# Startup of a Perceiver block on one core: padded float32 rows for tiles 0 and 1, loads reordered, mask maximum split

## What was changed

The 257th rows of tiles 0 and 1 are loaded as float32 into partition 0 of a zeroed buffer (`cl_row`, in the space of `v_blk`) and multiplied with all 128 partitions; later tiles keep the pieces. The loads are put in another order and cut: contexts of tile 0 in two halves, then a first part of the weights, tokens, a first part of the bias rows, context 1 and the mask, and only then the wait for the stored pieces. The first two token tiles and the float32 rows are loaded from ScalarE's queue. The Gram matrices of tile 0 come ahead of the transpose of its tokens, and the filler matmuls (`keep_warm`) go from 14 and 16 to 13 and 3. ScalarE clears `k_blk` in 12 instructions, one in each of its steps 1 to 12, in place of GpSimd's 3. The mask maximum is taken in four parts at three places of step 3. The position keys and the attention bias move from step 2 to step 4.

```diff
...
-    ("xwq", D), ("xwk", D), ("xwv", D), ("xwo", D),
-    ("awq", D), ("awk", D), ("awv", D), ("awp", D), ("awo", D),
+    ("ident", P), ("xwq", D), ("xwk", D), ("xwv", D), ("blk128", P), ("blk32", 32),
     ("xbq", 1), ("xbk", 1), ("xbv", 1), ("abq", 1), ("abk", 1), ("abv", 1), ("u", 1), ("v", 1), ("gamma", 1), ("beta", 1),
-    ("pe", POS), ("ident", P), ("blk32", 32), ("blk128", P), ("head8", 8), ("ones4", 4),
-    ("batch_row", P), ("batch_tile", TILES), ("lower", EXPERTS * EXPERTS),
+    ("batch_row", P), ("batch_tile", TILES),
+    ("xwo", D), ("awq", D), ("awk", D), ("awv", D), ("awp", D), ("awo", D),
+    ("pe", POS), ("head8", 8), ("ones4", 4), ("lower", EXPERTS * EXPERTS),
...
-EARLY_X, MORE_X = 4, 8
+FIRST_COLS = WEIGHT_AT["xwo"][0]
+EARLY_X, MID_X, MORE_X = 2, 4, 8
+FIRST_ROWS = ROW_AT["ln_g"][0]
+ROW_TILES = 2
+MASK_PARTS = 4
+MASK_COLS = S * S2 // 4 // MASK_PARTS
...
+        cl_row = v_blk[:].rearrange("p s b g o -> p (s b g o)")[:, 0:ROW_TILES * BT * GW].rearrange("p (b n) -> p b n", n=GW)
...
+            def load_pieces(i, slot):
+                pieces = piece_scratch[:, BT * i:BT * i + BT, :].rearrange("k b n -> k (b n)")
+                sp.dma_start(clw[0:NP2, slot], pieces.unsqueeze(1).broadcast_to([PIECES, PIECES, BT * GW])).then_inc(last_rows_in[slot], 16)
+                sp.dma_start(clm[0:NP2, slot], pieces.unsqueeze(0).broadcast_to([PIECES, PIECES, BT * GW])).then_inc(last_rows_in[slot], 16)
+
+            def load_main(i, slot):
+                sp.dma_start(c_sb[:, slot, :, :, 0:D], ctx_main[bass.ds(i, 1)].rearrange("o p b c d -> (o p) b c d")).then_inc(ctx_in[slot], 16)
+
             sp.dma_start(cl_all[:], ctx_last).then_inc(last_in, 16)
-            sp.dma_start(x_all[:, 0:EARLY_X, :], x_tok[:, 0:EARLY_X, :]).then_inc(x_in, 16)
-            sp.dma_start(w_sb[:, 0:EARLY_COLS], weights[:, 0:EARLY_COLS]).then_inc(weights_in, 16)
+            sp.dma_start(c_sb[:, 0, 0:2, :, 0:D], ctx_main[0, :, 0:2]).then_inc(ctx_half_in, 16)
+            sp.dma_start(c_sb[:, 0, 2:BT, :, 0:D], ctx_main[0, :, 2:BT]).then_inc(ctx_in[0], 16)
+            sp.dma_start(w_sb[:, 0:FIRST_COLS], weights[:, 0:FIRST_COLS]).then_inc(weights_in, 16)
+            sp.dma_start(x_all[:, EARLY_X:MID_X, :], x_tok[:, EARLY_X:MID_X, :]).then_inc(mid_x_in, 16)
+            sp.dma_start(row_sb[:, 0:FIRST_ROWS], rows[0:FIRST_ROWS].partition_broadcast(P)).then_inc(first_rows_in, 16)
+            load_main(1, 1)
+            sp.dma_start(mask_sb[:].bitcast(mybir.dt.uint8), mask).then_inc(mask_in, 16)
 
             def load_context(i, slot, on):
-                if on(0):
-                    if is_step(i, 0):
-                        sp.wait_ge(piece_done, PIECES)
-                    if on(2):
+                if on(0) and i >= ROW_TILES:
+                    if is_step(i, ROW_TILES):
+                        sp.wait_ge(last_zeros_set, 2)
+                        sp.wait_ge(pieces_stored, 16)
+                    else:
                         sp.wait_ge(g_ps, 2 * i - 2)
-                    sp.dma_start(c_sb[:, slot, :, :, 0:D], ctx_main[bass.ds(i, 1)].rearrange("o p b c d -> (o p) b c d")).then_inc(ctx_in[slot], 16)
-                    if is_step(i, 0):
-                        sp.dma_start(row_sb[:], rows.partition_broadcast(P)).then_inc(rows_in, 16)
-                        sp.wait_ge(pieces_stored, 16)
-
-                    pieces = piece_scratch[:, bass.ds(i * BT, BT), :].rearrange("k b n -> k (b n)")
-                    sp.dma_start(clw[0:NP2, slot], pieces.unsqueeze(1).broadcast_to([PIECES, PIECES, BT * GW])).then_inc(ctx_in[slot], 16)
-                    sp.dma_start(clm[0:NP2, slot], pieces.unsqueeze(0).broadcast_to([PIECES, PIECES, BT * GW])).then_inc(ctx_in[slot], 16)
-                if is_step(i, 0):
-                    sp.dma_start(mask_sb[:].bitcast(mybir.dt.uint8), mask).then_inc(mask_in, 16)
-                if is_step(i, 1):
-                    sp.dma_start(x_all[:, EARLY_X:MORE_X, :], x_tok[:, EARLY_X:MORE_X, :]).then_inc(more_x_in, 16)
...
-            pool.memset(clw[:], 0.0).then_inc(ones_set, 1)
-            pool.memset(clm[:], 0.0).then_inc(ones_set, 1)
+            pool.memset(cl_row, 0.0).then_inc(row_zeros_set, 1)
             pool.memset(c_sb[:, :, :, :, D:GW], 1.0).then_inc(ones_set, 1)
+            pool.wait_ge(row_zeros_set, 1)
+            pool.memset(cl_row[0:1, :, D:GW], 1.0).then_inc(ones_set, 1)
             pool.memset(cl_piece[:, 0:1, D:GW], 1.0).then_inc(last_ones_set, 1)
             pool.memset(cl_piece[:, 1:PIECES, D:GW], 0.0).then_inc(last_ones_set, 1)
-            pool.memset(k_blk[:, 0], 0.0).then_inc(zeros_set, 1)
+            pool.memset(clw[:], 0.0).then_inc(last_zeros_set, 1)
+            pool.memset(clm[:], 0.0).then_inc(last_zeros_set, 1)
...
-                for g in range(1, KB):
-                    if is_step(i, g):
-                        pool.memset(k_blk[:, g], 0.0).then_inc(zeros_set, 1)
-                if is_step(i, KB):
-                    pool.memset(v_blk[:], 0.0).then_inc(zeros_set, 1)
-                if is_step(i, KB + 1):
-                    pool.wait_ge(zeros_set, KB + 1)
+                if is_step(i, 3):
+                    pool.wait_ge(g_ps, 2 * ROW_TILES)
+                    pool.memset(v_blk[:], 0.0).then_inc(values_cleared, 1)
...
+            act.dma_start(x_all[:, 0:EARLY_X, :], x_tok[:, 0:EARLY_X, :]).then_inc(x_in, 16)
+            act.wait_ge(row_zeros_set, 1)
+            act.dma_start(cl_row[0:1, :, 0:D], ctx_last[0:ROW_TILES * BT, :].unsqueeze(0)).then_inc(last_row_in, 16)
...
+                if on(1) and i <= KB * HG:
+                    g, h = (i - 1) // HG, (i - 1) % HG
+                    act.activation(k_blk[:, g, h, :].rearrange("p (k n) -> p k n", k=KT), calm[:].unsqueeze(1).broadcast_to([P, KT, P]), ACT.Copy).then_inc(keys_cleared, 1)
...
+            def mask_parts(first, last):
+
+                dve.wait_ge(mask_in, 16)
+                for q in range(first, last):
+                    dve.tensor_reduce(flag_part[:, q:q + 1], mask_sb[:, MASK_COLS * q:MASK_COLS * q + MASK_COLS].bitcast(mybir.dt.int32), AX, ALU.max).then_inc(part_set, 1)
...
+                if is_step(i, 3):
+                    mask_parts(0, 2)
...
+                    mask_parts(2, 3)
...
-                    mask_flags()
...
+                    mask_parts(3, MASK_PARTS)
+                    mask_flags()
+                if is_step(i, 4):
+                    attention_bias()
+                    position_keys()
...
-            keep_warm(6, 14)
-            pe.wait_ge(weights_in, 16)
+            keep_warm(6, 13)
             ident = W("ident")
-            mm(bank[7][:, 0:POS], W("awp"), W("pe"), start=True, stop=True).then_inc(pos_keys, 1)
-            pe.wait_ge(bk_set, 1)
...
+                        if j < ROW_TILES:
+                            r = BT * j + b
+                            last = mm(o, cl_row[:, r, 0:D], cl_row[:, r, :], start=False, stop=n == 1)
+                        else:
+                            last = mm(o, clw[:, slot, b, 0:D], clm[:, slot, b, :], start=False, stop=n == 1)
...
+                        pe.wait_ge(ones_set, 2)
+                        pe.wait_ge(last_row_in, 16)
+                        pe.wait_ge(ctx_half_in, 16)
+                        gram(0)
+                        pe.wait_ge(ctx_in[slot], loads_in(j, slot, 1))
+                        gram(1)
+                        pe.wait_ge(weights_in, 16)
                     pe.wait_ge(x1_done, j + 1)
...
-                        keep_warm(6, 16)
-                    pe.wait_ge(ctx_in[slot], loads_in(j, slot, 3))
-                    gram(0)
+                        keep_warm(6, 3)
+                    else:
+                        pe.wait_ge(ctx_in[slot], loads_in(j, slot, 1))
+                        if j >= ROW_TILES:
+                            pe.wait_ge(last_rows_in[slot], 32 * (j // 2))
+                        gram(0)
...
+                if is_step(j, 2):
+                    key_bias()
+                    pe.wait_ge(abv_set, 1)
+                    mm(bank[6][:, P:2 * P], abv_cols[:], W("awo"), start=True, stop=True).then_inc(abo_ps, 1)
+                    pe.wait_ge(ftile_set, 1)
+                    mm(bank[6][:, 0:TILES], W("batch_row"), flag_tile[:], start=True, stop=True).then_inc(poison_sum, 1)
...
```

More of the change, by code:

```diff
@@ L113, in perceiver_kernel @@
         mask_sb = pos_sb[:].rearrange("p a t n -> p (a t n)")[:, 0:S * S2 // 4]
+        flag_part = sb("flag_part", [P, MASK_PARTS])
         cl_piece = sb("cl_piece", [P, PIECES, GW], bf16)
@@ L216, in perceiver_kernel @@
         o_ps_t, a_ps_t, cnt_ps_t = ymc_bank[:, 0:HG * OW], xnt_ps_t, xt_ps_t
-        weights_in, rows_in, late_weights_in = sem("weights_in"), sem("rows_in"), sem("late_weights_in")
+        weights_in, more_weights_in, rows_in, late_weights_in = (
+            sem("weights_in"), sem("more_weights_in"), sem("rows_in"), sem("late_weights_in"))
```

(96 more changed lines are left out.)

## What the kernel has to compute

```python
# x (128, 32, 128), ctx (128, 257, 128), mask (128, 1, 32, 257) bool, float32
q, k, v = heads(LN(x) @ wq + bq), heads(ctx @ wk + bk), heads(ctx @ wv + bv)   # 16 heads of 8
attn = where(mask, -inf, q @ k.T / sqrt(8))          # no softmax in the cross-attention
o = (attn @ v) @ wo + bo
x = x + LN(LN(x) + o) * ln_g + ln_b                  # cross-attention
x = x + relative_position_self_attention(LN(x))      # 32 x 32 scores, softmax, 16 heads
x = x + moe(LN(x))                                   # 8 experts, top 2, and 2 shared ones
```

## Where the time went without the edit

| | before |
|---|---|
| time, median of 3 runs (lowest to highest) | 457.12 us (454.56 to 457.88) |
| the profiled execution's own time | 455.03 us |
| its span in the trace | 453.2 us |
| TensorE matmul busy | 425.3 us (94%) |
| VectorE, ScalarE, GpSimd busy | 78%, 48%, 54% |
| matmul busy in 0 to 12 us, 12 to 24 us, 24 to 36 us | 8.43, 10.65, 11.75 us |
| matmul busy in each 12 us from 48 to 120 us | 12.00 us |
| granted TensorE clock in 0 to 12 us, 12 to 24 us, 24 to 36 us | 0.89, 0.97, 1.00 |
| share of TensorE in the chain that ended last | 87% |

### Profiler output for the unedited kernel

One profiled execution on the slowest core, in us unless ns is written; L12 is line 12 of the kernel. 1 busy time (PEld: TensorE's weight loads), 2 busy tenths in 40 slices (PEclk: granted clock), 3 DMA queues, 4 the chain that ended last, 5 costly groups with the idle time before them and its releaser, 6 DMA issues.

```text
span 453.2 us, 18887 instructions
## 1 busy us (share of the span) xinstructions
PE 425.3 (94%) x7202; PEld 333.8 (74%) x7202; DVE 351.7 (78%) x1457; ACT 218.5 (48%) x613; POOL 245.0 (54%) x465
## 2 busy tenths in 40 slices
PE   6999999999999999998878989887999999999996
PEld 6888999988888888886545556555576777667774
DVE  6788888876777667766556588776799999999994
ACT  1223444444544454443477777766344444444442
POOL 6756666666555655555566567775244333443331
PEclk9999999999999999999599999999899999999999
DMA  5886333345445568443246554300000000000000
GB/s 145 262 234 188 100 99 99 99 136 146 114 138 152 157 181 248 149 120 73 70 144 179 154 166 120 96 6 3 1 19 18 13 20 17 18 20 13 19 19 24
DMA packets 50409, 45.09 MB, mean 99 GB/s; under 512 B 3792, under 2 KB 42384, under 8 KB 50192
## 3 DMA queue, kind: packets, MB, share of 16 engines
q1 hardware_dynamic: 49920, 43.79, 33.9%
q10 hardware_dynamic: 400, 0.10, 0.1%
HBM read 31.19 MB, written 10.58 MB: 92 GB/s over the span
## 4 chain that ended last, share of the span: by engine, by line
PE 87%; DVE 4%; issue 3%; ACT 3%; DMA 2%; POOL 0%; SPq 0%; ACTq 0%; DVEq 0%
PE psum L1065 8%; PE psum L1052 6%; PE psum L935 6%; PE psum L1053 6%; PE psum L864 6%; PE psum L865 6%; PE psum L966 5%; PE psum L987 4%; PE psum L1041 4%; PE psum L1006 4%; PE psum L1049 3%; PE psum L931 3%; PE psum L1012 3%; PE psum L915 3%; PE psum L946 3%
## 5 line engine op out<-in xcount | busy, mean ns | idle before, releaser
L483 POOL TENSOR_TENSOR arena<-arena,half 128x1 f32<-128x1 f32 x32 | 17.5, 548 | 78.3 <-DVE arena L829 78.3
L864 PE MATMUL psum<-arena 128*128 128x129 f32 x256 | 49.8, 276 | 0.2 <-DMA arena<-piece_scratch 0.2
L865 PE MATMUL psum<-arena 128*128 128x129 f32 x256 | 49.5, 274 | 0.0
L726 DVE SCALAR_TENSOR_TENSOR arena<-row_sb,arena,psum 128x128 f32<-128x128 f32 x128 | 36.8, 382 | 15.4 <-PE psum L935 15.4
L477 POOL TENSOR_TENSOR arena<-arena 128x512 f32<-128x512 f32 x32 | 33.5, 1047 | 25.5 <-issue 11.9
L429 POOL TENSOR_TENSOR arena<-arena,half 128x1 f32<-128x1 f32 x32 | 17.5, 548 | 50.3 <-DVE arena L685 50.3
L506 ACT ACTIVATE pos_st<-psum 128x512 f32<-128x512 f32 x32 | 19.1, 597 | 52.8 <-PE psum L966 52.8
L1065 PE MATMUL psum<-w_sb,arena 128*128 128x128 f32 x320 | 41.1, 275 | 1.7 <-ACT arena L585 1.7
L1065 PEld LDWEIGHTS psum<-w_sb,arena 128*128 128x128 f32 x320 | 38.4, 192 | 3.4 <-ACT arena L585 2.2
L864 PEld LDWEIGHTS psum<-arena 128*128 128x128 f32 x256 | 40.4, 198 | 0.4 <-DMA arena<-piece_scratch 0.4
L865 PEld LDWEIGHTS psum<-arena 128*128 128x128 f32 x256 | 38.7, 191 | 0.0
(11 more groups left out here) (149 smaller groups left out, 1226.7 us busy)
## 6 DMA issues: line engine op xcount, KB each, us to landing
arena<-in_ctx_main SPq DMA_DIRECT2D x32, 512.0 KB
pos_scratch<-pos_st SPq DMA_DIRECT2D x32, 256.0 KB, 3.0
pos_sb<-pos_scratch SPq DMA_DIRECT2D x64, 128.0 KB, 2.9
k_blk<-k_all SPq DMA_DIRECT2D x64, 32.0 KB
out_x<-x_all SPq DMA_DIRECT2D x32, 64.0 KB, 1.5
pos_sb<-in_mask SPq DMA_DIRECT2D x1, 1028.0 KB, 5.0
arena<-piece_scratch SPq DMA_DIRECT2D x64, 9.1 KB
w_sb<-in_weights SPq DMA_DIRECT2D x1, 964.0 KB, 6.6
```

The lines of the kernel that those rows point to most:

```text
L726: dve.scalar_tensor_tensor(t_sb[:, slot, b, :], ROW("xbv"), g_sb[:, slot, b, D:GW], t_bank[:, b * D:(b + 1) * D], ALU.mult, ALU.add).then_ ...
L864: mm(o, c_sb[:, slot, b, 0, 0:D], c_sb[:, slot, b, 0, :], start=n == 0, stop=False)
L865: mm(o, c_sb[:, slot, b, 1, 0:D], c_sb[:, slot, b, 1, :], start=False, stop=False)
```

## Expected

TensorE was taken to set the pace from tile 0 onward. An earlier start (minus 7.2 us), fewer stalls (about 1 us more) and float32 rows (about 0.9 us cost) net about minus 7.3 us: 449.8 us, range 446.5 to 453.5.

## Measured

The edit saved 0.56% of the run time.

| | before | changed |
|---|---|---|
| time, median of 20 runs each (lowest to highest) | 458.02 us (454.56 to 461.37) | 457.22 us (450.83 to 464.93) |
| ratio of the runs | | 0.9944, 95% interval 0.992 to 0.9968 |
| span of the profiled execution | 453.2 us | 452.5 us |
| TensorE matmul busy | 425.3 us | 423.0 us |
| ScalarE busy | 48% | 51% |

By this ratio the kernel became faster by about half a per cent, where 7.3 us (1.6%) were forecast. The ratio leaves out runs more than 1.5% above the fastest of the same kernel; as one run of the changed kernel stands alone at 450.83 us, this drops nine of its 20, and over all runs the medians differ by only 0.8 us.

The account below looks back on a forecast made before the run.

Parts of the forecast that it names:

- The start: Tile 0: Gram needs only context and float32 rows, so key bias comes near 10.6 us, not 17.83: minus 7.2 us.
- Fewer stalls in tiles 1 and 2 give about 1 us more: TensorE in tiles 1 and 2: fewer stalls, a further gain of about 1 us.
- It lasts if the loads keep up: Loads up to tile 4's context: about 7.2 MB near 300 GB/s takes 24 us, in time for 28.5 us.
- The float32 rows: Row matmuls with float32 rows in place of bfloat16 ones: a cost of about 0.9 us.
- ScalarE's clears: Twelve clears of 1,024 elements on ScalarE: about 1.15 us each, mostly in its idle time.

## Looking back

### Why the prediction was wrong

**The main cause.** About 7 us were won at the start and more than half of them given back within four tiles, above all because loads that need no row pieces stand behind the wait for the stored pieces in SyncE's program. The second part of the weights, needed by the position-key matmul that the change put into step 1 (the step that tile 1's transpose opens), was issued only at 14.57 us, and TensorE stood idle for 2.80 us until it landed. With these loads put ahead of the wait and nothing else changed, that idle time was gone: tile 2's transpose came at 17.64 us in place of 20.93 and tile 5's at 35.66 in place of 38.71. Four runs of that kernel took 450.3 to 453.4 us, where the changed kernel has a median of 457.22 us in 20 runs and of 453.95 in 7 later ones. So the 3.05 us at tile 5 are shown; how much of them reaches the end is less sure.

**The start: right.** The forecast had the key bias of tile 0 at 10.6 us, 7.2 us earlier than before; it came at 10.88 us, 6.95 us earlier.

**"Fewer stalls in tiles 1 and 2 give about 1 us more": wrong in its sign.** The distances between transposes, changed against before: tile 1 to 2, 8.68 against 6.02 us; tile 2 to 3, 6.84 against 5.68; tile 3 to 4, 5.71 against 5.23. Together 4.3 us are lost, and with the 6.94 us lead at tile 1 this leaves 2.64 us at tile 4. The first loss is the wait for the weights. The second is an order of matmuls: the poison matmul came behind the key bias, and the next matmul group had to wait 0.67 us for a sum on VectorE that needs the poison. With the key bias put behind the poison matmul, as well as the loads ahead of the wait, that step took 5.88 us, against 7.05 with the loads alone. The third has a 0.42 us wait for VectorE, which does the attention bias (0.27 us) and the position keys (0.67 us) in that step; no run isolated it.

**"It lasts if the loads keep up": the step that failed.** The forecast compared 7.2 MB, at about 300 GB/s, with the moment at which tile 4's context is needed. The rate in loaded stretches was about right (275 to 336 GB/s in the DMA view's ten loaded slices from 16.8 us on), and contexts were not what came late. But the forecast took the queue as never empty, though the change kept a wait in the middle of it, and what SyncE waits for took longer: the store of the pieces landed 7.4 us after its issue in place of 3.3, beside much more traffic. That this traffic is the reason is argued and not shown. From 12 to 16 us the queue moved about 50 GB/s, and by 24 us the DMA view adds up to about 5.6 MB, where 7.2 were forecast. And the forecast checked one consumer, the context, and not the first one, the weights at the end of step 1. Tile 4's transpose, forecast for 28.5 us, came at 33.48.

**The float32 rows** cost more than the 0.9 us forecast: a group of float32 row matmuls takes 0.45 us from its start to the next instruction's, where the bfloat16 pair takes 0.12 us, and there are four such groups in tiles 0 and 1, 1.3 us together. Half of this lies ahead of tile 0's key bias and so is already within the 6.95 us.

**ScalarE's clears: right.** They take 1.05 to 1.06 us where 1.15 was estimated, and cost nothing that shows: the lead of 2.64 us at tile 5 is 2.59 us at tile 31.

**From the lead to the time.** The interval of the ratio, 0.3 to 0.8%, is 1.5 to 3.7 us and holds the 2.6 us of lead, but over all 20 runs the medians differ by only 0.8 us. The profiled execution ends with only 0.7 us: after 205 us, where the last cross-attention tiles drain and TensorE has gaps, its clock was at about half in 210 to 215 and 225 to 235 us, while before it was so in one stretch, 215 to 225 us. That this is due to the change is not shown, and the second profiles speak against it: the kernel before, run again, was at about half from 215 to 230 us, the changed kernel, run again, only from 225 to 235. With both the loads ahead of the wait and the key bias behind the poison matmul, the lead of 5.6 us lasted to tile 31, and the runs had a median of 450.31 us, 1.6% under before. That is close to the 449.8 us forecast for the change itself, but it took two further edits, and in part it is luck, as the lead was 5.6 us and not the 7.3 forecast.

### What to carry to other kernels

A wait in the program of the engine that issues loads holds back every load behind it, whatever that load needs: put the loads that are free to go ahead of the wait, and ask of each reordered load who reads it first. A transfer budget in MB over GB/s says only whether the queue could keep up; whether it is ever empty has to be read from the issue times. And when a head start is won, the next few waits decide what it is worth: compare the distances between the same event of successive tiles, which show in which step it is lost.

### What was not expected of the hardware

A wait of TensorE can cost more than its length. The second part of the weights came late in several runs. Behind a wait of 3.34 us for it, in a second execution of the changed kernel, and one of 2.22 us, in a run that only moved the key bias behind the poison matmul, the granted clock went to 0.50 (1.2 GHz of 2.4) for some 3 us, and the step was 1.4 to 1.6 us longer than the same step at full clock. Behind the 2.80 us wait of the changed kernel's first profile it stayed at 1.00, as this stretch just behind that wait shows (stretch and length, busy us and count of five engines, and then the clock, the DMA share and GB/s):

```profile
21.00:22.00 1.00, 1.00 (x12) 0.99 (x12) 0.00 (x0) 0.28 (x1) 0.00 (x0) 1.00 1.12 313
```

The Trainium skill (TensorE: Matmul & The Clock Gate, Part 1) has an idle TensorE fall to half its clock; the traces with the waits of 3.34 and 2.22 us agree, and the one with 2.80 us shows that a wait of this length need not bring it. Waits for contexts in step 27 of two other runs differ in the same way: behind 1.99 us the clock fell to 0.50, behind 1.75 us it stayed at 1.00.

VectorE was held up beside GpSimd's clears of `k_blk`, 3.51 us each. In the kernel before, its first conversion of 128 x 128 took 3.75 us beside the first clear, which ran from 2.80 to 6.31 us; in the changed kernel, where ScalarE does the clears, it took 0.24 us:

```profile
2.64 3.75 DVE L615 CAST cl_piece<-arena 128x128 bf16<-128x128 f32 x1 [2.64 <-DMA arena<-in_ctx_last]
```

```profile
2.83 0.24 DVE L645 CAST cl_piece<-arena 128x128 bf16<-128x128 f32 x1 [2.83 <-DMA arena<-in_ctx_last]
```

In a second execution of the kernel before it was the second conversion that took 3.21 us, and it ended at 6.41 us, again 0.1 us behind the clear. That the clear was the reason is argued from the overlap; no run put it back alone.
